# Another order of products in the units with a down product and a turn of rows, and one-pass transposes for the turn

**Profile.** One profiled execution on the slowest core, in us unless ns is written; L12 is line 12 of the kernel. 1 busy time (PEld: TensorE's weight loads), 2 busy tenths in 40 slices (PEclk: granted clock), 3 DMA queues, 4 the chain that ended last, 5 costly groups with the idle time before them and its releaser, 6 DMA issues.

```text
span 906.7 us, 20365 instructions
## 1 busy us (share of the span) xinstructions
PE 858.5 (95%) x6773; PEld 488.6 (54%) x6773; DVE 749.1 (83%) x1381; ACT 692.8 (76%) x1525; POOL 479.7 (53%) x678
## 2 busy tenths in 40 slices
PE   8987766899999999999999999999999999999997
PEld 6744222245555565556556565555555565555542
DVE  6489999978888878888888878888888878888844
ACT  3543545668888888888888888888888888888896
POOL 8141053025666656666666656666666656666530
PEclk9998688999999999999999999999999999999999
DMA  5875050112433333233243333333323333332216
GB/s 159 188 231 184 2 122 25 31 40 62 96 83 84 83 78 77 65 79 74 71 95 84 84 83 78 79 71 81 75 64 91 83 82 86 80 87 54 52 17 186
DMA packets 86200, 78.04 MB, mean 86 GB/s; under 512 B 11416, under 2 KB 75680, under 8 KB 86064
## 3 DMA queue, kind: packets, MB, share of 16 engines
q1 hardware_dynamic: 72416, 66.49, 26.8%
q0 software_dynamic: 12672, 9.59, 8.2%
q10 hardware_dynamic: 1008, 0.66, 0.3%
HBM read 56.65 MB, written 21.69 MB: 86 GB/s over the span
## 4 chain that ended last, share of the span: by engine, by line
PE 86%; DVE 12%; ACT 1%; issue 1%; DMA 0%; ACTq 0%; DVEq 0%
PE ps L1081 27%; PE ps L1096 26%; PE ps L1071 9%; PE ps L1138 8%; DVE maxima L875 6%; PE ps L1126 4%; PE ps L1131 3%; PE ps L1109 2%; PE ps L982 1%; DVE xnT L857 1%; PE ps L1154 1%; PE ps L1103 1%; PE ps L987 1%; DVE stage L848 1%; PE ps L993 1%
## 5 line engine op out<-in xcount | busy, mean ns | idle before, releaser
L875 DVE TENSOR_REDUCE maxima<-ps 128x1 f32<-128x512 f32 x1024 | 639.7, 682 | 100.4 <-PE ps L1081 93.2
L589 ACT ACTIVATE probs<-ps 128x512 f32<-128x512 f32 x1024 | 540.3, 602 | 142.8 <-PE ps L1071 127.2
L1081 PE MATMUL ps<-qk 64*128 64x512 f32 x1024 | 421.0, 475 | 34.6 <-DVE maxima L875 33.7
L1071 PE MATMUL ps<-qk 64*128 64x512 f32 x1024 | 380.2, 456 | 0.0
L1081 PEld LDWEIGHTS ps<-qk 64*128 64x128 f32 x1024 | 187.4, 188 | 225.2 <-DVE maxima L875 182.9
L1096 PE MATMUL ps<-probs,v_all 128*9 128x512 f32 x2048 | 271.5, 603 | 1.7 <-ACT o_sb L595 1.1
L484 POOL DMA_INDIRECT acc<-result,idx x72 | 119.3, 1657 | 134.2 <-issue 125.6
L1138 PE MATMUL ps<-xg_T,gu_w 64*128 64x128 f32 x1152 | 189.0, 284 | 0.4
L1071 PEld LDWEIGHTS ps<-qk 64*128 64x128 f32 x1024 | 173.2, 186 | 10.0 <-ACT probs L589 8.0
L1138 PEld LDWEIGHTS ps<-xg_T,gu_w 64*128 64x128 f32 x1152 | 159.7, 186 | 22.7 <-PE ps L1138 2.8
L447 POOL DMA_INDIRECT xg<-rows,idx x72 | 72.9, 1012 | 55.9 <-issue 42.8
(11 more groups left out here) (150 smaller groups left out, 615.0 us busy)
## 6 DMA issues: line engine op xcount, KB each, us to landing
gu_w<-L_ffn_w_gate SPq DMA_DIRECT2D x72, 128.0 KB
gu_w<-L_ffn_w_up SPq DMA_DIRECT2D x72, 128.0 KB
dn_w<-L_ffn_w_down SPq DMA_DIRECT2D x72, 128.0 KB
qk<-q_parts SPq DMA_DIRECT2D x126, 64.0 KB
qk<-k_parts SPq DMA_DIRECT2D x126, 64.0 KB
k_parts<-stage SPq DMA_DIRECT2D x23, 256.0 KB, 3.3
q_parts<-stage SPq DMA_DIRECT2D x16, 256.0 KB, 3.5
rows<-x_sb SPq DMA_DIRECT2D x1, 2112.0 KB, 10.4
```

The costliest lines, as they stand in the source:

```text
L589: act.activation(probs[:, u % NPB, q, h, :], ps[:, BANK_OF[job], :], ACT.Exp).then_inc(s_read, 1)
L875: dve.tensor_reduce(maxima[:, p % 2, qt, h, k:k + 1], ps[:, x_bank(i), :], AX.X, ALU.max, negate=True).then_inc(x_read, 1)
L1071: pe.matmul(ps[:, bank, :], t[r, 1, kt * P:(kt + 1) * P], t[r, 0, q * CH:(q + 1) * CH], start=True, stop=True).then_inc(s_filled, 1)
L1081: pe.matmul(ps[:, bank, :], t[r, 0, qt * P:(qt + 1) * P], t[r, 1, k * CH:(k + 1) * CH], start=True, stop=True).then_inc(x_filled, 1)
```

**Old kernel.**

- median of 3 runs: 910.55 us (909.55 to 911.73)
- profiled execution: 908.43 us, span 906.7 us
- mean granted TensorE clock: 0.977
- PE busy: 858.5 us (95%)
- DVE busy: 749.1 us (83%)
- ACT busy: 692.8 us (76%)
- POOL busy: 479.7 us (53%)

**Reference program.**

```python
xn = _layernorm(x, axis=-1)
# attention, H = 16 heads of D = 8
scores = einsum('bhqd,bhkd->bhqk', q, k) / sqrt(D)
attn = einsum('bhqk,bhkd->bhqd', softmax(scores), v)
# experts: the two best of 8 for each row, weighed by g
logits = xt @ router_w.T
topk_vals, topk_idx = top_k(logits, 2)
g = sigmoid(topk_vals); g = g / (g.sum(-1) + 1e-10)
for e in range(8):
    h = silu(xt @ w_gate[e]) * (xt @ w_up[e])      # 128 -> 256
    out = out + ge[:, None] * (h @ w_down[e])      # 256 -> 128
x = x + attn @ Wo + bo + out
```

**Modification.** The `rows` units get a list of their own, `ROWS_DOWN`; `gate` and `up` keep the old one under the name `HIDDEN`. In `ROWS_DOWN` half 0's first piece comes first, the first maximum is ("max", 1, 0) at the third place, the other maxima stand at places 5, 6 and 11, and three items lie between piece (0, 1) and piece (1, 0). ACT reads a `rows` job after the third score in place of the fourth. Waits that named a certain score or maximum now name the last or first of the unit. The turn's product gets `is_transpose=True`.

```diff
+HIDDEN = (the old MIXED)
+ROWS_DOWN = (("piece", 0, 0), ("score", 1, 0), ("max", 1, 0), ("piece", 0, 1), ("max", 0, 0), ("max", 1, 1), ("score", 0, 0),
+             ("piece", 1, 0), ("score", 0, 1), ("piece", 1, 1), ("max", 0, 1), ("score", 1, 1))
+PIECE_BEHIND = {"rows": 3, "gate": 4, "up": 4}
...
-    items = MIXED if u in EXPERT_AT else LAST if u >= LAST_S else ALONE if u < 0 else PLAIN
+    if u in EXPERT_AT:
+        items = ROWS_DOWN if EXPERT_AT[u][0] == "rows" else HIDDEN
...
+                taken += 1
+                if u in EXPERT_AT and taken == PIECE_BEHIND[EXPERT_AT[u][0]]:
+                    read.append(EXPERT_AT[u])
...
+        def scores_filled(u):
+            return max(s_full("score", u, h, q) for h in range(2) for q in range(2))
+        def scores_taken(u):
+            return max(s_taken("score", u, h, q) for h in range(2) for q in range(2))
+        def first_of(kind, u):
+            return next(i for i in items_of(u) if i[0] == kind)[1:]
...
-                    sp.wait_ge(s_filled, s_full("score", KT * (p - NQ) + KT - 1, 0, 1))
+                    sp.wait_ge(s_filled, scores_filled(KT * (p - NQ) + KT - 1))
...
                     if kind == "score":
                         weights(u, h, q)
-                if u in EXPERT_AT:
-                    take_expert(*EXPERT_AT[u])
+                        taken += 1
+                        if u in EXPERT_AT and taken == PIECE_BEHIND[EXPERT_AT[u][0]]:
+                            take_expert(*EXPERT_AT[u])
...
-                if kt == 0 and (h, q) == (1, 0):
+                if kt == 0 and (h, q) == first_of("score", u):
...
-                if qt == 0 and h == 0 and k == 0:
+                if qt == 0 and (h, k) == first_of("max", x - LX):
...
-                pe.wait_ge(s_read, s_taken("score", v, 0, 1))
+                pe.wait_ge(s_read, scores_taken(v))
...
                         mm = pe.matmul(ps[:, bank, 64 * h:64 * h + 64], xg[r, c % 4, 0:E], ident[r, r],
-                                       start=(h == 0 and c < 2), stop=(h == 1))
+                                       start=(h == 0 and c < 2), stop=(h == 1), is_transpose=True)
```

More of the change, by code:

```diff
@@ L52 @@
 PLAIN = (("max", 0, 0), ("score", 1, 0), ("max", 0, 1), ("score", 1, 1), ("max", 1, 0), ("score", 0, 0), ("max", 1, 1), ("score", 0, 1))
-MIXED = (("max", 0, 0), ("score", 1, 0), ("piece", 0, 0), ("score", 1, 1), ("piece", 0, 1), ("max", 1, 0),
-         ("max", 0, 1), ("piece", 1, 0), ("score", 0, 0), ("piece", 1, 1), ("score", 0, 1), ("max", 1, 1))
+HIDDEN = (("max", 0, 0), ("score", 1, 0), ("piece", 0, 0), ("score", 1, 1), ("piece", 0, 1), ("max", 1, 0),
+          ("max", 0, 1), ("piece", 1, 0), ("score", 0, 0), ("piece", 1, 1), ("score", 0, 1), ("max", 1, 1))
+ROWS_DOWN = (("piece", 0, 0), ("score", 1, 0), ("max", 1, 0), ("piece", 0, 1), ("max", 0, 0), ("max", 1, 1), ("score", 0, 0),
+             ("piece", 1, 0), ("score", 0, 1), ("piece", 1, 1), ("max", 0, 1), ("score", 1, 1))
+PIECE_BEHIND = {"rows": 3, "gate": 4, "up": 4}
 ALONE = (("max", 0, 0), ("max", 1, 0), ("max", 0, 1), ("max", 1, 1))
@@ L86, in items_of @@
 def items_of(u):
-    items = MIXED if u in EXPERT_AT else LAST if u >= LAST_S else ALONE if u < 0 else PLAIN
+    if u in EXPERT_AT:
+        items = ROWS_DOWN if EXPERT_AT[u][0] == "rows" else HIDDEN
+    else:
+        items = LAST if u >= LAST_S else ALONE if u < 0 else PLAIN
     return [i for i in items if not (i[0] == "score" and not 0 <= u < U) and not (i[0] == "max" and u >= LAST_S)]
@@ L102, in numbers @@
     for u in UNITS:
+        taken = 0
         for n, (kind, a, b) in enumerate(items_of(u)):
@@ L114, in numbers @@
                 filled.append(EXPERT_AT[u])
-        if u in EXPERT_AT:
-            read.append(EXPERT_AT[u])
         if u in MT_AT:
@@ L435, in clear_shift @@
             def clear_shift(p):
-                pool.wait_ge(s_filled, s_full("score", KT * (p - NQ) + KT - 1, 0, 1))
+                pool.wait_ge(s_filled, scores_filled(KT * (p - NQ) + KT - 1))
                 for h in range(2):
```

**After the run.** The edit saved 1.6% of the run time.

The changed kernel takes 895.66 us (median of 6 runs, 893.54 to 897.71) against 909.82 us for the kernel before on the same chip: a ratio of 0.984, interval 0.9821 to 0.9858. That is 14.2 us less. The forecast was 19.5 us less (891.0) with a range of 881 to 901. The profiled execution took 895.68 us with a span of 893.9, 12.8 us less than that of before.

What follows compares the result with a forecast made beforehand. PE was taken as the bound, by a path through both halves' pieces, with DVE's first reduction setting the new rows unit. Gain 22.4 - 1.3 - 1.0 - 0.6 = 19.5 us, so 891.0 us, range 881 to 901.

Steps and rivals of the forecast that it cites:

- The rows unit: Units with turns and down products: start to `weigh` falls from 2.27 to 1.95 us, 22.4 us over 70 units.
- Half 0's five slots: In a rows unit, five loads of 0.11 us precede half 0's turn matmul, which starts at 0.55.
- the release of piece (1, 0): In a rows unit, `half_done` lets half 1's piece load at 0.83 us in place of 1.17.
- the wait of the fourth maximum: In a rows unit, three banks make it wait for DVE's first reduction, until 1.51 us; `weigh` follows at 1.95.
- The price of a transpose in a row half: Each turned half costs one slot of 0.11 us in place of two, 0.22 a unit in the old order.
- ACT's cover: ACT's gap of 0.1 to 0.2 us lets copies precede the fourth `exp` in rows units at no cost.
- `take_out`: ACT's 0.60 us step falls into nine rows units and delays the next unit's last score: 1.3 us lost.
- the small loss behind `split_max`: Nine rows units follow it, with DVE some 0.1 us late for the first reduction: 1.0 us lost.
- The order's share: In rows units, the new list with one-pass transposes gives 0.32 us, against 0.22 for transposes alone in the old order.
- the slower rival: Rows units lose the full clock if transposes don't hold it: +2.6 us a unit at half clock; chance 4%.
- the order gains nothing: Only transposes pay, 0.22 us a rows unit, 15 us: 895; within a rival of 18%.
- The first rival: Maxima don't hold the rows unit and PE's own 1.82 us stands: about 29 us gained, 881; chance 12%.

Runs made afterwards that it cites:

- e1: Kernel before with one-pass transposes alone, old list kept and ACT reading a rows job after the fourth score: 896.52 us, ratio 0.9864.
- e2: Changed kernel with the turn as an ordinary two-pass product, so new list and earlier reading alone: 900.21 us, ratio 0.9897.
- e4: Changed kernel with ACT reading a rows job after the fourth score, as before the change: 904.95 us, ratio 0.9955.
- e9: Changed kernel with two added waits on POOL, so its product and gather wait until split_max is done: 889.74 us, ratio 0.977.
- e7: Kernel before with one-pass transposes, old order, and ACT reading a rows job after the third score: 895.01 us, ratio 0.9843.
- e3: Changed kernel with the first maximum ahead of the first score in rows units: 891.10 us, ratio 0.9796.
- e8: The changed kernel run once more, nothing altered: 895.77 us, ratio 0.9842.
- e6: Changed kernel with the first maximum ahead of the first score and split_max behind the next unit's first reduction: 882.57 us, ratio 0.9714.
- e5: Changed kernel with split_max moved behind the first reduction of the next unit on DVE: 887.36 us, ratio 0.9758.

**Why the prediction was right, and where it missed.**

**The rows unit: right, to the place.** Half 0's five slots and the release of piece (1, 0) (0.83 forecast, 0.85 measured), the first reduction (0.77, 0.78), the wait of the fourth maximum (1.51, 1.52), `weigh` (1.95, 1.95). 70 units went from 237.5 us to 218.4 in sum; 22.4 was forecast for them without the losses, and 19.1 came.

**The price of a transpose in a row half: right.** One slot of 0.11 a half: 0.22 in the old order (3.24 to 3.01 in e1) and 0.09 on top of the new one (3.01 in e2 to 2.92), for 2.04 to 1.95 in the forecast.

**ACT's cover: right.** e4 takes it away and a gate unit grows by 0.33. The copies end at 2.89 (2.9 forecast) and the fourth `exp` at 3.38:

```profile
411.23 0.38 ACT L633 ACTIVATE result<-ps,gate 128x128 f32<-128x128 f32 x1
411.48 0.62 ACT L606 ACTIVATE probs<-ps 128x512 f32<-128x512 f32 x1
```

`take_out` cost less than put down for it: gate units with u mod 8 = 2, which follow it, went from 2.846 to 2.885, 9 x 0.04 = 0.35 us, not 1.3.

**The failed step: the small loss behind `split_max`.** The text put it at 0.1 us in nine rows units, 1.0 us. The units at 5 went from 84.7 to 87.2 us, while nine rows units at 0.32 less would have made them 81.8: the loss is 5.4 us. Two things were missed. The list of who stands behind `split_max` named only rows units, but gate units at that place follow a rows unit whose fourth reduction ends later against the next unit's start, and up units are there as well. And nothing was put down for POOL, which stands in the text with its busy share alone (38.61 of 60 us), though in the trace of before POOL already stretches the subtraction to 664 ns and more in the nine rows units: e9 shows that 4.8 us of the loss are DVE held up beside POOL. Those 4.4 us above the forecast, less 0.95 at `take_out`, are all but the whole of the difference between 19.5 and the 15.8 us that the expert units gave.

**The order's share.** The forecast took 0.22 a unit for the transposes alone and 0.32 for the two parts together, so 0.10 a unit, 7 us, was the order's. In the rows units away from the split it is there (0.09), in sum it isn't: e1 without it has the same expert units (659.4 against 659.3). What it gains in the rows unit it loses at 5, and some two thirds of that loss come with the early reading that it needs (e7: 3.4 of 5.3 us). It is the collision that takes most of it: with POOL's waits (e9), order and early reading make the expert units 5.2 us shorter than those of e1. POOL's waits on e1 itself weren't run, but in its units at 5 no split instruction is over 250 ns. Nor is the order worth nothing by itself: without the transposes it shortens the expert units by 11.5 us (e2), the transposes without the order by 15.7 (e1), and the two gains overlap.

**The rivals.** The clock stayed at 1.00 in the rows unit, with two transposes in it, so the slower rival had no part; the rule on transposes in the Trainium skill's TensorE: Matmul & The Clock Gate, Part 4 (PE-mode transpose), isn't borne out among other matmuls. The measured time lies where the rival "the order gains nothing" put it (895, a sum without the small losses). In the rows unit that rival is wrong, since the unit falls by 0.32; in the sum of the expert units it holds, because what the order gained was lost behind `split_max`. The first rival, PE's own 1.82, was not reached even with DVE's floor moved away (e3), because ACT's floor (1.48) stands only 0.04 below DVE's (1.52).

**The rest of the time.** The part ahead of unit 28 ran from 191.7 to 199.3 us in the twelve profiled executions, in no relation to the edits, and twice with the same kernel at 198.1 and 195.2. A difference of 2 to 3 us between two profiled spans is therefore no effect here. The granted clock of that part, a mean of stretches at 2.4 and at 1.2 GHz, goes with its length, though not in every run; the changed kernel, then e8, which is the same kernel (columns as in the earlier trace rows):

```profile
0.00:198.08 198.08, 161.68 (x897) 83.31 (x897) 162.90 (x333) 95.90 (x182) 61.42 (x58) 0.84 0.41 112
```

```profile
0.00:195.19 195.19, 156.15 (x898) 81.65 (x898) 163.10 (x333) 96.02 (x182) 61.28 (x58) 0.90 0.43 114
```

It is 0.92 in the shortest (e6) and 0.86 in the longest (e2), but also 0.86 in e5 at 195.6. In the expert units it is 1.00 in all twelve. What makes the clock differ ahead of them wasn't tried.

**What to carry to other kernels.**

Where several engines empty one engine's banks, price a new order by the first emptying of a unit (where its product stands, and which later product waits for the bank), for each of the emptying engines: moving one floor away shows the next, here DVE's at 1.52, then ACT's at 1.48, and below them PE's own, 1.38 by the forecast, which no run reached. A short instruction on VectorE can last until the GpSimd instruction beside it ends, so before a step is moved in time, look at what GpSimd runs at the new place; a wait on the engine that has time (POOL, 0.66 us in the unit shown) gave back 4.8 us in all. And make an edit's parts separately: each of these two alone gives most of the gain, both together hardly more than the larger, and what the second would have added was lost in other units, to a collision.

**What the runs showed of the hardware.**

The two row halves of the array run ahead of each other: in the rows unit after, half 1's third load, of ("max", 1, 1), is at 409.07, ahead of half 0's turn at 409.16 and its maximum at 409.27, which stand earlier in the program. A wait stops both: the last score, in half 1, loads only at 410.25, with the maximum of half 0 (410.24) whose wait stands ahead of it. A true transpose of 64 float32 columns in a row half is one load of 0.14 and one matmul of 0.22 (216 ns, 144 of them), and it takes one slot of 0.11 in its half. Small VectorE operations on SBUF were stretched from 0.18 and 0.19 us to 0.42 and 0.60 beside a GpSimd gather and a GpSimd product.
